# A vision tower's expert stage: how the biases enter PSUM and how the sigmoid gate is formed

### Which function is being tuned?

```python
def _L0_ffn_ref(x, router_w, router_b, w1, b1, w2, b2):
    DIM = 256; HIDDEN = 1024; E = 8; B, S = (2, 1024)   # 2048 tokens arrive as (8, 256, 256)
    logits = jnp.einsum('bsd,de->bse', x, router_w) + router_b
    top1 = jnp.argmax(jax.nn.softmax(logits, axis=-1), axis=-1)
    out = jnp.zeros_like(x)
    for i in range(E):
        h = jnp.einsum('bsd,df->bsf', x, w1[i]) + b1[i]
        a, g = jnp.split(h, 2, axis=-1)
        y = jnp.einsum('bsh,hd->bsd', a * jax.nn.sigmoid(g), w2[i]) + b2[i]
        out = out + jnp.where((top1 == i)[..., None], y, 0.0)
    return out
...
h = h + _L0_attn_ref(_layernorm(h, axis=-1), ...)
h = h + _L0_ffn_ref(_layernorm(h, axis=-1), ...)
```

### Which lines change?

Before, the biases came in as 128 partitions, VectorE split them into three bfloat16 parts at the start of the stage, and they went to scratch tensors in DRAM and back as 24 rows; a bfloat16 selector of 24 x 128 per expert, made by GpSimd and copied by VectorE, picked the expert's rows, and the bias product closed each PSUM bank. After, the biases are loaded as rows twice (rows 0 to 7 and 32 to 39), after half of the attention output was turned; ScalarE writes their fp32r high part, VectorE subtracts to leave the low part in rows 32 to 39, and rows between are zero. VectorE makes one column of 0 and 1 per block, which is broadcast to 128 columns as the weights of the bias product. That product now begins each bank; in the hidden layer's value bank it stands ahead of the waits for the tokens' and weights' low parts. The bias split on VectorE moves from ahead of the routing part to behind it, and TensorE reads no expert number any more. The gate was 0.5 tanh + 0.5 in one VectorE instruction and its product with the value in a second; now one instruction forms (tanh + 1) times the value, and the factor 0.5 is applied by the two instructions that copy the turned units out of PSUM. The core of the diff:

```diff
-        bias = sb("bias", [P, B1 + B2])
-        bias3 = sb("bias3", [P, NPART, B1 + B2], BF16)
-        b1s = sb("b1s", [NPART * EXPERTS, 2 * HID], BF16)
-        b2s = sb("b2s", [NPART * EXPERTS, D], BF16)
-        pick = sb("pick", [NPART * EXPERTS, EXPERTS, P], BF16)
+        bias2 = sb("bias2", [LOW + EXPERTS, D])
+        bias_p = sb("bias_p", [LOW + EXPERTS, 2 * HID + D], F32R)
+        row_no = sb("row_no", [LOW + EXPERTS, 1], I32)
+        row_f = sb("row_f", [LOW + EXPERTS, 1])
+        pick = sb("pick", [LOW + EXPERTS, BLOCKS], F32R)
...
+        bias1 = attn[0:LOW + EXPERTS, :, :].rearrange("r a n -> r (a n)")
...
-            sp.dma_start(bias[:, 0:B1], b1.rearrange("e (a n) -> (e a) n", n=B1)).then_inc(bias_in, 16)
-            sp.dma_start(bias[:, B1:], b2.rearrange("e (a n) -> (e a) n", n=B2)).then_inc(bias_in, 16)
...
-            sp.wait_ge(bias_split, 1)
-            for a in range(NPART):
-                sp.dma_start(b1p_dram[a].rearrange("(p n) -> p n", p=P), bias3[:, a, 0:B1]).then_inc(bias_sent, 16)
-                sp.dma_start(b2p_dram[a].rearrange("(p n) -> p n", p=P), bias3[:, a, B1:]).then_inc(bias_sent, 16)
-            sp.wait_ge(bias_sent, 16 * 2 * NPART)
-            sp.dma_start(b1s[:, :], b1p_dram.rearrange("a (e n) -> (a e) n", e=EXPERTS)).then_inc(bias_back, 16)
-            sp.dma_start(b2s[:, :], b2p_dram.rearrange("a (e n) -> (a e) n", e=EXPERTS)).then_inc(bias_back, 16)
+            sp.wait_ge(attn_turned, TT // 2)
+            for at in (0, LOW):
+                sp.dma_start(bias1[at:at + EXPERTS, :], b1[:, :]).then_inc(bias_in, 16)
+                sp.dma_start(bias2[at:at + EXPERTS, :], b2[:, :]).then_inc(bias_in, 16)
...
-            pool.memset(pick_f[:, :, :], 0.0).then_inc(made, 1)
...
-            for a in range(NPART):
-                pool.affine_select(out=pick_f[:, :, :], in_=pick_f[:, :, :], compare_op=ALU.not_equal, fill=1.0,
-                                   base=-EXPERTS * a, pattern=[[-1, EXPERTS], [0, P]],
-                                   channel_multiplier=1).then_inc(made, 1)
-                pool.wait_ge(made, 13 + a)
+            pool.wait_ge(made, 11)
+            pool.iota(row_no[:, :], pattern=[[1, 1]], base=0, channel_multiplier=1).then_inc(made, 1)
+            pool.wait_ge(made, 12)
...
-            pe.wait_ge(bias_back, 32)
+            pe.wait_ge(bias_split, 2)
...
-            def products(out, x, w, start=True):
+            def products(out, x, w, stop):
 
                 pairs = ((0, 0), (1, 0), (0, 1))
                 n = len(x[0])
                 for i, (a, b) in enumerate(pairs):
                     for c in range(n):
-                        pe.matmul(out, x[a][c], w[b][c], start=(start and i == 0 and c == 0), stop=False)
-
-            def picked(e):
-                return pick[:, bass.ds(e, 1), :].rearrange("r o p -> r (o p)")
-
-            def hidden(e, k, half):
-
-                pe.wait_ge(w1_low, HALVES * k + half + 1)
+                        ins = pe.matmul(out, x[a][c], w[b][c], start=False, stop=(stop and i == 2 and c == n - 1))
+                return ins
+
+            def picked(k):
+                return pick[:, k:k + 1].broadcast_to([LOW + EXPERTS, P])
+
+            def hidden(k, half):
+
                 for part in range(2):
                     cols = part * HID + half * HH
                     bank = 2 * half + part
-                    products(psum[:, bank, :], [[x[:, c, :] for c in range(KC)] for x in xt],
-                             [[w[:, half, c, part, :] for c in range(KC)] for w in w1p])
-                    ins = pe.matmul(psum[:, bank, :], picked(e), b1s[:, cols:cols + HH], start=False, stop=True)
+                    pe.matmul(psum[:, bank, :], picked(k), bias_p[:, cols:cols + HH], start=True, stop=False)
+                    if part == 0:
+                        pe.wait_ge(x_low, k + 1)
+                        pe.wait_ge(w1_low, HALVES * k + half + 1)
+                    ins = products(psum[:, bank, :], [[x[:, c, :] for c in range(KC)] for x in xt],
+                                   [[w[:, half, c, part, :] for c in range(KC)] for w in w1p], True)
                 ins.then_inc(h_made, 1)
...
-            def output(e, k, half):
+            def output(k, half):
+                if half == 0:
+                    if k:
+                        pe.wait_ge(y_out, k)
+                    pe.matmul(psum[:, 6, 0:D], picked(k), bias_p[:, 2 * HID:], start=True, stop=False)
                 pe.wait_ge(u_low, HALVES * k + half + 1)
                 pe.wait_ge(w2_low, HALVES * k + half + 1)
-                if half == 0 and k:
-                    pe.wait_ge(y_out, k)
-                products(psum[:, 6, 0:D], [[v[:, half, c, :] for c in range(HC)] for v in ut],
-                         [[w[:, half, c, :] for c in range(HC)] for w in w2p], start=(half == 0))
+                ins = products(psum[:, 6, 0:D], [[v[:, half, c, :] for c in range(HC)] for v in ut],
+                               [[w[:, half, c, :] for c in range(HC)] for w in w2p], half == 1)
                 if half:
-                    pe.matmul(psum[:, 6, 0:D], picked(e), b2s[:, :], start=False, stop=True).then_inc(y_made, 1)
-
-            def expert_of(k):
-                return pe.value_load(block_i[0:1, k:k + 1], min_val=0, max_val=EXPERTS - 1)
+                    ins.then_inc(y_made, 1)
...
                 act.wait_ge(u_turned, HALVES * k + half + 1)
-                act.activation(ut[0][:, half, :, :], psum[:, 4 + half, :].rearrange("p (c n) -> p c n", c=HC), ACT.Copy
-                               ).then_inc(u_out, 1)
+                act.activation(ut[0][:, half, :, :], psum[:, 4 + half, :].rearrange("p (c n) -> p c n", c=HC), ACT.Copy,
+                               scale=0.5).then_inc(u_out, 1)
 
             def expert_of(k):
                 return act.value_load(block_i[0:1, k:k + 1], min_val=0, max_val=EXPERTS - 1)
 
+            act.wait_ge(bias_zero, 1)
+            act.wait_ge(bias_in, 16 * 4)
+            for at in (0, LOW):
+                act.activation(bias_p[at:at + EXPERTS, 0:2 * HID], bias1[at:at + EXPERTS, :], ACT.Copy).then_inc(bias_high, 1)
+                act.activation(bias_p[at:at + EXPERTS, 2 * HID:], bias2[at:at + EXPERTS, :], ACT.Copy).then_inc(bias_high, 1)
...
             def split_biases():
 
-                dve.wait_ge(bias_in, 32)
-                dve.wait_ge(made, 15)
-                follow(dve.tensor_copy(pick[:, :, :], pick_f))
-                for a in range(NPART):
-                    follow(dve.tensor_copy(bias3[:, a, :], bias[:, :]))
-                    if a < NPART - 1:
-                        follow(dve.tensor_tensor(bias[:, :], bias[:, :], bias3[:, a, :], ALU.subtract))
-                dve.engine_nop().then_inc(bias_split, 1)
+                dve.wait_ge(bias_high, 4)
+                dve.tensor_tensor(bias_p[LOW:, 0:2 * HID], bias1[LOW:, :], bias_p[LOW:, 0:2 * HID].bitcast(F32),
+                                  ALU.subtract).then_inc(bias_split, 1)
+                dve.tensor_tensor(bias_p[LOW:, 2 * HID:], bias2[LOW:, :], bias_p[LOW:, 2 * HID:].bitcast(F32),
+                                  ALU.subtract).then_inc(bias_split, 1)
...
+            dve.memset(bias_p[:, :].bitcast(F32), 0.0).then_inc(bias_zero, 1)
...
+            follow(dve.tensor_copy(row_f[:, :], row_no[:, :]))
+            counted_step(dve.tensor_scalar(row_f[LOW:, :], row_f[LOW:, :], -float(LOW), None, ALU.add))
             follow(dve.tensor_copy(floats[:, :], ints[:, :]))
             dve.engine_nop().then_inc(consts, 1)
-            split_biases()
...
-            follow(dve.tensor_copy(block_i[:, :], block_f[:, 0, :]))
+            counted_step(dve.tensor_copy(block_i[:, :], block_f[:, 0, :]))
+            follow(dve.tensor_scalar(pick[:, :], block_f[0:LOW + EXPERTS, 0, :], row_f[:, :], None, ALU.is_equal))
...
                 dve.wait_ge(tanh_done, n)
-                dve.tensor_scalar(eg[:, half, :], eg[:, half, :], 0.5, 0.5, ALU.mult, ALU.add).then_inc(gate_step, 1)
-                dve.wait_ge(gate_step, n)
                 if k:
                     dve.wait_ge(u_turned, n - HALVES)
-                dve.tensor_tensor(u[:, half, :], psum[:, 2 * half, :], eg[:, half, :], ALU.mult).then_inc(gated, 1)
+                dve.scalar_tensor_tensor(u[:, half, :], eg[:, half, :], 1.0, psum[:, 2 * half, :], ALU.add, ALU.mult
+                                         ).then_inc(gated, 1)
...
                 dve.wait_ge(u_out, HALVES * k + half + 1)
-                dve.tensor_tensor(ut[1][:, half, :, :], psum[:, 4 + half, :].rearrange("p (c n) -> p c n", c=HC),
-                                  ut[0][:, half, :, :].bitcast(F32), ALU.subtract).then_inc(u_low, 1)
+                dve.scalar_tensor_tensor(ut[1][:, half, :, :], psum[:, 4 + half, :].rearrange("p (c n) -> p c n", c=HC),
+                                         0.5, ut[0][:, half, :, :].bitcast(F32), ALU.mult, ALU.subtract
```

(29 more changed lines are left out.)

### What did one profiled run look like?

The page is one execution under the profiler, slowest core; times in us unless marked ns, Lnnn a source line. Parts: engine busy times, 40 slices in busy tenths (PEclk is TensorE's granted clock), DMA queues, the critical chain, the costliest instruction groups (busy, mean ns, idle before and its releaser), DMA issues. The chain is left out here.

```text
span 928.9 us, 15570 instructions
## 1 busy us (share of the span) xinstructions
PE 667.4 (72%) x5864; PEld 502.7 (54%) x5864; DVE 580.5 (62%) x930; ACT 399.6 (43%) x622; POOL 291.4 (31%) x305
## 2 busy tenths in 40 slices
PE   0007680788676899688886577079989799999994
PEld 0004250777555589576664466046656566676663
DVE  6895651579666127699821454337677577877881
ACT  0026410445333345155531243046556466666661
POOL 5000002003122410511124604334435435555554
PEclk9999995569888895799999676579989899999999
DMA  9103329403454310422213903810443245231000
GB/s 230 36 0 151 131 85 147 67 10 85 80 84 72 79 44 1 119 76 79 55 36 96 369 8 116 167 35 18 169 152 117 87 151 168 66 135 30 23 24 1
DMA packets 42561, 83.61 MB, mean 90 GB/s; under 512 B 9141, under 2 KB 29199, under 8 KB 39800
## 3 DMA queue, kind: packets, MB, share of 16 engines
q1 hardware_dynamic: 34664, 61.35, 23.3%
q0 software_dynamic: 7008, 19.69, 8.4%
q10 hardware_dynamic: 816, 1.57, 1.3%
HBM read 64.28 MB, written 19.23 MB: 90 GB/s over the span
## 5 line engine op out<-in xcount | busy, mean ns | idle before, releaser
L1290 PE MATMUL psum<-w1p,xt 128*128 128x512 f32 x552 | 157.8, 423 | 24.4 <-DVE xt L1594 24.4
L1587 DVE TENSOR_TENSOR w1p<-w1s,w1p 128x2048 fp32r<-128x2048 f32 x46 | 129.7, 2821 | 46.9 <-ACT w1p L1391 46.9
L1290 PEld LDWEIGHTS psum<-w1p,xt 128*128 128x128 f32 x552 | 101.8, 198 | 57.8 <-DVE xt L1594 28.4
L1169 POOL TENSOR_TENSOR w2p<-w2s,w2p 128x1024 fp32r<-128x1024 f32 x46 | 109.4, 2377 | 0.0
L845 DVE TENSOR_REDUCE negm<-ps_attn 128x2 bf16<-128x512 f32 x128 | 83.0, 685 | 41.2 <-PE ps_attn L613 40.7
L558 POOL COPY q<-mrow 8x1024 bf16<-8x1024 bf16 x32 | 33.2, 1037 | 197.3 <-ACT mrow L766 197.3
L1391 ACT ACTIVATE w1p<-w1s 128x2048 fp32r (+1 forms) x46 | 88.2, 1920 | 13.3 <-DMA relay<-in_router_b 9.8
L835 DVE COPY st<-ps_attn 128x512 f32<-128x512 f32 x64 | 44.2, 691 | 70.2 <-PE ps_attn L597 70.2
L853 DVE TENSOR_TENSOR st<-ps_attn,st 128x512 f32<-128x512 f32 x128 | 81.7, 683 | 7.0 <-PE ps_attn L635 6.9
L611 PE MATMUL ps_attn<-k,q 96*128 96x256 bf16 x256 | 70.3, 304 | 16.6 <-DMA k<-k_scratch 15.6
L1290 PE MATMUL psum<-w2p,ut 128*128 128x256 f32 x552 | 77.0, 289 | 4.3 <-POOL w2p L1169 3.5
(11 more groups left out here) (212 smaller groups left out, 1121.9 us busy)
## 6 DMA issues: line engine op xcount, KB each, us to landing
w1s<-in_w SPq DMA_DIRECT2D x8, 2048.0 KB, 7.7
k<-k_scratch SPq DMA_DIRECT2D x192, 64.0 KB, 2.3
w2s<-in_w SPq DMA_DIRECT2D x8, 1024.0 KB, 10.8
xb<-xs_scratch POOLq DMA_DIRECT2D x23, 256.5 KB, 3.0
rpv<-in_ext_v POOLq DMA_DIRECT2D x32, 128.0 KB, 2.8
q_scratch<-parts SPq DMA_DIRECT2D x24, 128.0 KB, 1.8
k_scratch<-parts SPq DMA_DIRECT2D x24, 128.0 KB, 1.9
wave<-in_wave_w SPq DMA_DIRECT2D x4, 760.0 KB, 15.8
```

Source lines behind the costliest of these rows:

```text
L1169: pool.tensor_tensor(w2p[1][:, half, :, :], w2s[:, bass.ds(e % WSLOTS, 1), half * HC:(half + 1) * HC, :].rearrange("p o c n -> p (o c) n") ...
L1290: pe.matmul(out, x[a][c], w[b][c], start=(start and i == 0 and c == 0), stop=False)
L1587: dve.tensor_tensor(w1p[1][:, half, :, :, :], w1s[:, bass.ds(e % WSLOTS, 1), :, :].rearrange("p o c (a h n) -> p (o c) a h n", a=2, h=HALV ...
```

### How long did it take before?

| what | value |
|---|---|
| time, median of 3 runs | 926.1 us (925.27 to 928.95) |
| the profiled execution: own time, span | 930.53 us, 928.9 us |
| PE, PEld busy | 667.4 us (72%), 502.7 us (54%) |
| DVE, ACT, POOL busy | 580.5 us (62%), 399.6 us (43%), 291.4 us (31%) |
| routing part begins (first instruction of the stage) | 504.89 us |
| first token matmul of block 0 | 606.40 us |
| two successive splits of w1's half 0 on ScalarE, in steady blocks | 792.67 and 805.23 us |
| granted TensorE clock, 760 to 880 us | 1.00 of full speed |
| loads of w2 in the chain of waits, share of the span | 3% |

### What did the forecast say?

It took VectorE's chain to bound the routing start, and VectorE's chain and a nearly full TensorE the blocks. Routing 4, steady blocks 10 and earlier blocks 4 sum to 18 us: 908 us, range 900 to 918.

### Faster or slower?

New time over old: 1.0058, so slower.

The changed kernel takes 933.6 us (median of 8 runs, 931.25 to 936.59), the kernel before beside it 928.94 us (8 runs): a ratio of 1.0058, 95% interval 1.0036 to 1.008. It is slower by about half a per cent where 908 us was forecast. The ratios in this document are the recorded ones, with their intervals; the quotient of the two medians can differ from them by up to 0.2% (here it is 1.0050).

What follows compares the result with a forecast made beforehand.

Steps and rivals of the forecast that it cites:

- the price of the bias products: In the blocks: each of four hidden fp32r bias products takes 0.26 us in place of 0.32, 0.2 us per block.
- the steady blocks: Fourteen blocks: VectorE's and TensorE's shorter chains allow some 0.7 of 12.56 us each, 10 us in all.
- TensorE's gap of 0.62 us in front of the token split: Steady block, ahead of half 0: TensorE's one gap; the split comes 0.42 us sooner, a 0.32 us bias product fills what is left.
- the instruction that disappears: Gate on VectorE, ahead of the token split: 0.42 us goes, so the split comes 0.42 us sooner.
- the nine earlier blocks: Blocks before the steady ones, partly held by experts' weight loads: an estimated 0.45 us each, 4 us.
- The routing part: Start of routing: selector and bias split leave VectorE's path, TensorE's 4.17 us idle time ends; 4 us gained.
- The way it might have ended slower: Blocks, VectorE: both w1 splits take the longer time, 1.36 us per block, 19 us; ends at 927 us. Slower: 0.02.

### Why was the prediction wrong?

**The step that failed is the price of the bias products.** The prediction took an fp32r bias product for as long as one weight product, 1.58/6 = 0.26 us, in place of 0.32 us, and so a gain of 0.2 us per block. The kernel lost instead: each hidden bias product, four in a block, became 0.10 us dearer. Weight products of 128 rows follow each other closely, as each weight load runs ahead under the product before it. The bias product has 40 rows; its load of 0.18 us began only after the last product, and the next load only 0.24 us after it ended. A bias product with its six weight products took 2.00 us after the change and 1.90 us before it; with the operands of the bias widened to 128 rows, the added ones zero, it took 1.62 us, 1.39 us of it for the six. So a hidden bias product cost 0.61 us after and 0.51 us before, against 0.23 us where its rows match. The load itself is what grew: 0.18 us for 40 fp32r rows, where 24 bfloat16 rows had taken 0.09 us.

**This is the main cause of the slowdown:** with nothing but the number of rows changed from 40 to 128, the steady block fell from 13.07 to 12.08 us, and the time from 933.6 us (1.0058 of the kernel before) to 908.4 us (0.9829 of it). The kernel before had 12.57 us per block; from the twelfth token split to the end the changed kernel took 5.8 us more (174.1 against 168.3 us), and the whole kernel 4.7 us more. Not all of the 25 us between 40 and 128 rows is the rows' doing as far as the traces show: 10.6 us lie in the steady blocks, and 11 us in stretches (stages ahead, routing, first two intervals between token splits) where single profiles with the same rows differ too. The mechanisms that the prediction counted on were there, and the price of the 40-row products ate them.

The Trainium skill, page "TensorE: Matmul & The Clock Gate", section "LDWEIGHTS (loading the stationary operand)", says that a load of 32 rows takes as long as one of 128, since only its columns count. The traces agree: 182 ns for 40 rows in the changed kernel and about 190 ns for 128 rows. The same page, section "The mechanism", says in its list of what overlaps that loads overlap with running matmuls only where the row groups differ. The section's opening also lets a load go ahead into a background weight buffer. The traces of this case do not bear out the "only": loads of the same rows ran ahead (128 behind 128, 40 behind 40), and those where 40 rows met 128 waited; here the measurement decides.

**What bounds a block was read one wait deep.** The prediction saw TensorE's gap of 0.62 us in front of the token split and took it that VectorE's and TensorE's savings would both come out of the block. A second loop lay just behind: the output row on VectorE, the output's products, half 1 of the hidden layer, the tanh, ScalarE's copies and its splits of w2 and w1, VectorE's residual of w1, and the next output row. In the kernel before this round took 0.56 us from the output row to the output's products, 5.31 us from there to the tanh and 6.52 us to the next output row: 12.39 us, only 0.18 us under the block of 12.57 us that the token split set. After the change the token split no longer made TensorE wait, and this loop set the block. From the output row to the output's bias product 0.46 us pass, from there to the tanh 6.06 us on TensorE (788.92 to 794.98), and from the tanh to the next output row 6.53 us on the other engines: 13.05 us, the block. With 128 rows the same sum is 0.46 + 5.09 + 6.53 = 12.08 us, again the block. So what TensorE spends between the output's first product and the tanh counts in full in both kernels, and the change had put work there: two dearer bias products, and the output's own bias product, which had stood behind the output and outside the loop. Put back to the end of its bank, with the rest of the change in place, it gave 12.74 us per block, 0.33 us less; the sum there is 0.47 + 5.74 + 6.54 = 12.75 us. The prediction did not look at what moving it to the front would do.

**The gate: the direction was right, the size was off both ways.** The prediction gave 0.42 us per steady block for the instruction that disappears. With the new gate alone a steady block gained 0.18 us, from 12.57 to 12.39, because the second loop is only that far behind: there its sum is 0.56 + 5.30 + 6.53 = 12.39 us. For the nine earlier blocks it gave 4 us for everything; with the gate alone the way from the first to the twelfth token split, eleven blocks, fell by 9.5 us, though 3.1 us of that lie in the first two, where TensorE's granted clock rose sooner. Four times in the other nine the old scaling instruction had stood still beside GpSimd's subtraction, for 6.9 us in all, and the new one, which reads PSUM, never took over 0.69 us. The new gate alone gave 915.53 us, 0.9892 of the kernel before; the change as a whole is at 1.0058 of it. The bias part therefore cost some 1.7% (1.0058/0.9892); it was not run alone.

**The routing part** was forecast 4 us shorter, and TensorE's idle time of 4.17 us there did vanish. From the start of the stage to the last tile's statistics the changed kernel was 3.8 us ahead (55.6 us against 59.4 us), but the first token matmul came only 2.1 us sooner (99.4 us against 101.5 us): between them lies the scatter of the rows into DRAM, whose end the first block waits for. The lead up to the statistics shows in all five profiles: 58.7 and 59.4 us with the old routing code, 54.4 to 55.6 us with the new. The routing part as a whole varied by 3.6 us between the two kernels with the same old code, so how much of the 4 us stays is open.

**The way it might have ended slower** was named wrongly: both residuals of w1 on VectorE were to take the longer time. One of them did grow, from 3.71 to 4.66 us, as GpSimd's subtraction now falls wholly within it, and the other stayed at 2.36 us. But in the steady blocks of the changed kernel TensorE no longer waited for the token split behind it, so this was not the loss. It showed where the output's loop was shorter: TensorE waited for the token split 0.25 us with the gate alone (the residual took 3.98 us) and 0.69 us with 128 rows (4.40 us), though in both the round through the output row still adds up to the block.

That the 128-row kernel stands at the 908 us of the prediction does not bear out its sum: the steady blocks gained less than it said (0.49 us where 0.7 was said) and the earlier ones more (11.6 us where 4 were said, 4.9 of them in the first two intervals, where the clock rose sooner). That the two numbers meet is luck.

### What carries over to other kernels?

Look at when a small product's weight load starts, not at how long its matmul lasts: between products of another number of rows its load stands bare on both sides, and zero rows up to the neighbours' number can be the cheaper form (2.00 to 1.62 us for a part here). Before crediting a removed wait, follow the loop that comes next behind it, and sum it over one round: here it stood at 12.39 us under a block of 12.57, and left 0.18 us of the 0.42 us that the gate's instruction took. When an instruction is moved, ask on which side of such a loop it lands, and look in the early, irregular part of the kernel for instructions that sometimes take several times their usual time; taking one of them away gave more than the steady blocks did.

### What did the runs show of the hardware?

- Whether a weight load ran ahead depended on its neighbours: 40 rows between products of 128 rows started with its matmul, 40 behind 40 started 0.12 us before it, and 128 zero-padded rows 0.12 to 0.23 us before it.
- VectorE stood still under GpSimd's subtraction of 2.4 us in two forms: the residual of w1, with two SBUF inputs, took 4.66 us where the whole subtraction fell within it and 2.36 us where it hardly overlapped one, and the old gate scaling, SBUF to SBUF, took 2.71 in place of 0.42 us. Instructions with one input from PSUM were not held up: the one new gate instruction that lay wholly beside a subtraction, with the gate alone, took 0.69 us, and the units' residual, which lay wholly beside one 21 to 25 times in each of the five kernels, took 0.67 to 0.69 us there as elsewhere. The Trainium skill, page "GPSIMD Engine Reference", section "1. Specifications", says that GpSimd's SBUF interfaces are shared with VectorE, and that VectorE's instructions with two SBUF inputs or in a two-port mode contend for them. The traces agree for the residual with two SBUF inputs (4.66 and 2.36 us) and for the inputs from PSUM; whether the old scaling, with one SBUF input, ran in a two-port mode no run shows.
- TensorE's granted clock was 0.50 of full speed when the blocks began and rose to 1.00 at 604 us with 128 rows (first token matmul at 600.0 us) and at 621 us with the output bias last (604.5 us), with TensorE at work on the first blocks in both; the first two intervals between token splits took 21.3 and 26.7 us. One profile of each does not show what set it.
